# Window attention and a 3x3 convolution on one core: one pair of stacks, a new order of each engine's work, the affine step on VectorE

### Which function is being tuned?

```python
def _gn(v, G=32, eps=1e-05):
    g = v.reshape(B_, G, C_ // G, H_, W_)
    m = jnp.mean(g, axis=(2, 3, 4), keepdims=True)
    s = jnp.var(g, axis=(2, 3, 4), keepdims=True)
    return ((g - m) / jnp.sqrt(s + eps)).reshape(v.shape)

def _L0_conv_ref(x, ac_w, ac_b, qkv_w, proj_w, proj_b):
    g = (x * ac_w[None, :, None, None] + ac_b[None, :, None, None]) * x
    g = jnp.clip(g, 0.0, 6.0)
    qkv = jnp.einsum('bchw,dc->bdhw', g, qkv_w)
    ...
    attn = jnp.einsum('wnqd,wnkd->wnqk', q, k) * scale
    attn = jax.nn.softmax(attn, axis=-1)
    o = jnp.einsum('wnqk,wnkd->wnqd', attn, v)
    ...
    out = jnp.einsum('bchw,dc->bdhw', o, proj_w) + proj_b[None, :, None, None]
    return out

def _L1_conv_ref(inp, W, bias):
    out = jax.lax.conv_general_dilated(inp, W, window_strides=(1, 1), padding=((1, 1), (1, 1)), dimension_numbers=('NCHW', 'OIHW', 'NCHW'))
    return out + bias[None]
...
x = x + _L0_conv_ref(_gn(x), L0_conv_ac_w, L0_conv_ac_b, L0_conv_qkv_w, L0_conv_proj_w, L0_conv_proj_b)
x = x + _L1_conv_ref(_gn(x), L1_conv_W, L1_conv_bias)
```

### Which lines change?

There is one pair of stacks, `q_bd` and `k_pl`, each with three buffers, and both passes of the scores read it; `q_pl` and `k_bd` and their loads are gone (removed lines are mostly left out below; they stand in the listing). In the first pass the stationary side is now one head's half of `q_bd` and the moving side `k_pl`, so a block has 32 matmuls of 64 columns in place of 16 of 128. The stages have new leads (Q and K are projected and stacked three units ahead, the split g four), and the work of a unit stands in a new order on every engine; on TensorE each block of transposed scores comes ahead of the weighing of the block before it. `aff`, the affine step of the image, is a `tensor_scalar` on VectorE; it was an activation on ScalarE. Runs of the stages before and after the loop are longer by the larger leads.

```diff
-        q_pl = sb("q_pl", [P, TWO, HG, UT], F16)
-        k_bd = sb("k_bd", [P, TWO, HG, HJ, UT], F16)
-
-        k_pl = sb("k_pl", [P, TWO, HG, UT], F16)
-        q_bd = sb("q_bd", [P, TWO, HG, HJ, UT], F16)
+        k_pl = sb("k_pl", [P, BUFS, HG, UT], F16)
+
+        q_bd = sb("q_bd", [P, BUFS, HG, HJ, UT], F16)
 
...
 
...
+        def iterations(eng, b, one, late=None, at=1 - FIRST):
+
+            def live_at(i):
+                return lambda lead: 0 <= i + lead < UNITS
+            for i in range(-FIRST, FIRST):
+                if i == at and late:
                     late()
...
+                one(i, i % BUFS, live_at(i))
+            with eng.Fori(0, (UNITS - 2 * FIRST) // BUFS) as t:
+                for k in range(BUFS):
+                    one(t * BUFS + (FIRST + k), (FIRST + k) % BUFS, live_at(FIRST))
+            for i in range(UNITS - FIRST, UNITS + FIRST):
+                one(i, i % BUFS, live_at(i))
...
+                    def write(which, lo, hi, sent):
+                        after(sp, lo, n + 3)
+                        after(sp, hi, n + 3)
+                        to = stackd[m, which]
                         sp.dma_start(to[:, 0:2, :], qk[:, 2 * which:2 * which + 2, :]).then_inc(sent, 16)
                         sp.dma_start(to[:, 2, :], qk[:, 1 + which, :]).then_inc(sent, 16)
-
-                    def plain(to, src, event):
-                        rows = src.rearrange("(r g a) s t -> r (a s) g t", r=HR, g=HG)
+                    if live(1):
+                        mb = (m + 1) % BUFS
+                        after(sp, m_hi_done, n + 1)
+                        after(sp, m_lo_done, n + 1)
+                        after(sp, st_done, n + 1 - BUFS)
                         for r in range(HR):
...
+                            for k in range(2):
+                                at = 64 * r + ROWS + k
+                                sp.dma_start(q_bd[at:at + 1, mb, :, :, :].rearrange("o g j (p t) -> o (g j p) t", p=PAIRS),
+                                             m_pair[32 * r:32 * r + 32, k, :]).then_inc(m_in, 16)
+                    if live(3):
+                        after(sp, q_in, n + 2)
+                        after(sp, k_in, n + 2)
+                        write(0, q_lo_done, q_hi_done, q_sent)
+                        write(1, k_lo_done, k_hi_done, k_sent)
+                        after(sp, st_done, n + 3 - BUFS)
+                        after(sp, q_sent, n + 3)
+                        q_rows = stackd[m, 0].rearrange("(r g j d) s t -> r j (d s) g t", r=HR, g=HG, j=HJ)
                         for r in range(HR):
                             for j in range(HJ):
                                 at = 64 * r + HROWS * j
...
+                                sp.dma_start(q_bd[at:at + HROWS, m, :, j, :], q_rows[r, j]).then_inc(q_in, 16)
+                        after(sp, k_sent, n + 3)
+                        k_rows = stackd[m, 1].rearrange("(r g a) s t -> r (a s) g t", r=HR, g=HG)
                         for r in range(HR):
...
+                            sp.dma_start(k_pl[64 * r:64 * r + ROWS, m, :, :], k_rows[r]).then_inc(k_in, 16)
...
+                    if live(2):
+                        if peeled(i, -2) and b == 0:
+                            act.wait_ge(pool_set, 10)
+                        after(act, v_done, n + 2)
+                        after(act, pv_done, n + 2 - BUFS)
+                        for e in range(2):
+                            a.copy(v_columns(e, (m + 2) % BUFS), v_heads(e)).then_inc(v_out, 1)
+                    if live(3):
+                        after(act, k_done, n + 3)
+                        after(act, k_sent, n + 2)
+                        a.copy(qk[:, 2, :], ps[:, GB, :]).then_inc(k_hi_done, 1)
+                    if live(0):
+                        exps(n, 1)
+                    if live(1):
+                        after(act, mt_done, n + 1)
+                        after(act, m_in, n)
                         a.mul(m_pair[:, 0, :], ps[0:PAIRS * HEADS, M_B, 0:P], 1.0 / PAIR_MAX).then_inc(m_hi_done, 1)
...
+                    if live(3):
+                        after(act, q_done, n + 3)
+                        after(act, q_sent, n + 2)
                         a.copy(qk[:, 1, :], ps[:, GA, :]).then_inc(q_hi_done, 1)
-                    if "R" in on:
-                        after(act, proj_done, n - 2)
-                        after(act, x1_done, n - 3)
+                    if live(0):
+                        exps(n, 2)
+                        guesses(n, 0)
+                        exps(n, 3)
+                    if live(4):
+                        after(act, g32_done, n + 4)
+                        after(act, v_done, n + 4 - BUFS)
+                        a.copy(g_hi[:, (m + 4) % BUFS, :], g32).then_inc(g_hi_done, 1)
+                    if live(-1):
+                        after(act, proj_done, n - 1)
+                        after(act, x1_done, n - 2)
                         a.activation(res.rearrange("p (y n x) -> p n y x", y=WS, n=UW),
                                      ps[:, GB, :].rearrange("p (n y x) -> p n y x", y=WS, n=UW), ACT.Identity,
                                      scale=ws[:, R_RES:R_RES + 1], bias=vecs[:, 2:3]).then_inc(res_done, 1)
...
+                    if live(0):
+                        guesses(n, 1)
+                    if live(1):
+                        exps(n + 1, 0)
...
+                    if live(3):
+                        after(dve, gpre_done, n + 3)
+                        after(dve, g_lo_done, n + 2)
+                        v.tensor_scalar(g32.rearrange("p (n y x) -> p y n x", n=UW, y=WS),
+                                        gpre.rearrange("p (y n x) -> p y n x", y=WS, n=UW),
+                                        0.0, G_MAX, ALU.max, ALU.min).then_inc(g32_done, 1)
+                    if live(-1):
                         scale(n - 1, 0)
...
+                    if live(1):
+                        row_max(n + 1, 1)
+                    if live(4):
+                        row, col = pixels(i + 4)
+                        if peeled(i, -4):
+                            after(dve, x_lo_done, b * CUNITS - 1)
+                        after(dve, gpre_done, n + 3)
+                        v.tensor_scalar(aff.rearrange("p (r c) -> p r c", r=WS), img[:, bass.ds(row, WS), bass.ds(col, UCOL)],
+                                        cf[:, A_SLOPE:A_SLOPE + 1], cf[:, A_OFF:A_OFF + 1], ALU.mult, ALU.add).then_inc(aff_done, 1)
+                    if live(-4):
+                        row, col = pixels(i - 4)
+                        after(dve, x1_done, n - 4)
+                        v.bn_stats(st[:, bass.ds(i - 4, 1), :].rearrange("p a s -> p (a s)"),
                                    img[:, bass.ds(row, WS), bass.ds(col, UCOL)]).then_inc(bn_done, 1)
-                    if "C" in on:
-                        row_max(3)
-                    if "G" in on:
+                    if live(1):
+                        row_max(n + 1, 2)
+                    if live(-1):
+                        scale(n - 1, 1)
+                    if live(1):
+                        row_max(n + 1, 3)
...
+                    if live(1):
+                        after(dve, m_hi_done, n + 1)
+                        v.scalar_tensor_tensor(out=m_pair[:, 1, :], in0=ps[0:PAIRS * HEADS, M_B, 0:P], scalar=1.0 / PAIR_MAX,
+                                               in1=m_pair[:, 0, :], op0=ALU.mult, op1=ALU.subtract).then_inc(m_lo_done, 1)
+                    if live(3):
+                        after(dve, k_hi_done, n + 3)
+                        v.tensor_tensor(qk[:, 3, :], ps[:, GB, :], qk[:, 2, :], ALU.subtract).then_inc(k_lo_done, 1)
+                        after(dve, q_hi_done, n + 3)
+                        v.tensor_tensor(qk[:, 0, :], ps[:, GA, :], qk[:, 1, :], ALU.subtract).then_inc(q_lo_done, 1)
+                    if live(2):
+                        row_max(n + 2, 0)
...
-                    def scores(p):
-
-                        after(pe, max_done, n + 1, p)
+                    def scores(d, md, p):
+
+                        after(pe, max_done, d, p)
                         settle(pe)
                         for g in range(HG):
-                            for w in range(2):
-                                tok = slice((2 * p + w) * WIN, (2 * p + w + 1) * WIN)
-                                for r in range(HR):
-                                    rows = slice(64 * r, 64 * r + ROWS)
-                                    mm = t_.matmul(ps[64 * w:64 * w + 64, S_B + r, g * P:g * P + P],
-                                                   q_pl[rows, (m + 1) % TWO, g, tok], k_bd[rows, (m + 1) % TWO, g, :, tok],
-                                                   start=True, stop=True)
+                            for j in range(HJ):
+                                for w in range(2):
+                                    tok = slice((2 * p + w) * WIN, (2 * p + w + 1) * WIN)
```

(147 more changed lines are left out.)

111 lines of the change are left out of this document (16 added, 95 removed).

### What did one profiled run look like?

One profiled execution on the slowest core, in us unless ns is written; L12 is line 12 of the kernel. 1 busy time (PEld: TensorE's weight loads), 2 busy tenths in 40 slices (PEclk: granted clock), 3 DMA queues, 4 the chain that ended last, 5 costly groups with the idle time before them and its releaser, 6 DMA issues. The chain is left out here.

```text
span 1793.6 us, 62241 instructions
## 1 busy us (share of the span) xinstructions
PE 1177.2 (66%) x25315; PEld 686.1 (38%) x25315; DVE 990.1 (55%) x1379; ACT 824.8 (46%) x1231; POOL 578.0 (32%) x502
## 2 busy tenths in 40 slices
PE   1466666676567767587747665675766667657886
PEld 0244434444344444233314443443444444433332
DVE  7544444444454542699965543544444444418998
ACT  1345545455445553444424554454554555434443
POOL 4122322223222222466521232222231322225665
PEclk8568777777777775699965876776786777658999
DMA  5454544444454550022336453444453544400111
GB/s 207 118 134 126 136 114 115 110 125 125 121 119 114 133 134 22 1 94 100 106 115 161 133 132 103 121 113 107 123 133 97 132 116 127 110 2 12 58 47 71
DMA packets 169202, 191.30 MB, mean 107 GB/s; under 512 B 30208, under 2 KB 145280, under 8 KB 167936
## 3 DMA queue, kind: packets, MB, share of 16 engines
q1 hardware_dynamic: 168960, 187.58, 38.8%
HBM read 118.29 MB, written 67.11 MB: 103 GB/s over the span
## 5 line engine op out<-in xcount | busy, mean ns | idle before, releaser
L485 ACT ACTIVATE work<-ps,ws 128x1024 f32<-128x1024 f32 x256 | 283.9, 1109 | 319.4 <-PE ps L915 317.8
L693 DVE TENSOR_REDUCE m_all<-ps 128x16 f32<-128x1024 f32 x256 | 311.7, 1218 | 133.9 <-PE ps L899 133.7
L940 PE MATMUL ps<-work,v_ext 128*32 128x64 f32 x8192 | 216.1, 261 | 206.5 <-ACT work L485 202.1
L401 POOL TENSOR_TENSOR g_lo<-work,g_hi 128x512 f16<-128x512 f32 x64 | 74.4, 1162 | 673.8 <-ACT g_hi L525 673.8
L940 PEld LDWEIGHTS ps<-work,v_ext 128*32 128x32 f32 x8192 | 166.4, 134 | 248.1 <-issue 125.0
L395 POOL TENSOR_SCALAR work<-work 128x256 f32<-128x256 f32 x128 | 108.5, 848 | 349.5 <-DVE work L687 349.5
L948 PE MATMUL ps<-work,adds 128*32 128x128 f32 x4096 | 210.8, 334 | 0.0
L861 PE MATMUL ps<-work,c_hi 128*128 128x512 f16 x384 | 151.0, 393 | 68.3 <-DVE work L781 68.2
L719 DVE BATCH_NORM_STATS2 st<-img (+1 forms) x64 | 44.4, 694 | 252.7 <-POOL img L408 252.7
L572 ACT CAST work<-work 128x640 f16<-128x640 f32 x128 | 91.7, 718 | 144.4 <-DVE work L777 97.5
L781 DVE TENSOR_TENSOR work<-work 128x640 f16<-128x640 f32 x128 | 152.9, 1197 | 5.0 <-ACT work L572 4.6
(11 more groups left out here) (125 smaller groups left out, 2020.5 us busy)
## 6 DMA issues: line engine op xcount, KB each, us to landing
stack_scratch<-work SPq DMA_DIRECT2D x128, 256.0 KB, 2.2
k_bd<-stack_scratch SPq DMA_DIRECT2D x256, 96.0 KB
q_pl<-stack_scratch SPq DMA_DIRECT2D x128, 192.0 KB, 3.6
q_bd<-stack_scratch SPq DMA_DIRECT2D x256, 96.0 KB
k_pl<-stack_scratch SPq DMA_DIRECT2D x128, 192.0 KB, 4.9
stack_scratch<-work SPq DMA_DIRECT2D x128, 128.0 KB, 2.1
out_dram<-work SPq DMA_DIRECT2D x32, 512.0 KB, 2.7
img<-in_x_dram SPq DMA_DIRECT2D x8, 1024.0 KB, 13.8
```

Source lines behind the costliest of these rows:

```text
L485: a.activation(probs[:, p % 2, :], ps[:, ST_B:ST_B + 2, :].rearrange("p w t -> p (w t)"), ACT.Exp, scale=ws[:, R_EXP:R_EXP + 1]).then_inc( ...
L693: v.tensor_reduce(m_all[:, 0, :, p], ps[:, S_B:S_B + 2, :].rearrange("p r (a k) -> p (r a) k", k=WIN), AX.X, ALU.max).then_inc(max_done, 1)
L940: t_.matmul(ps[32 * k:32 * k + 32, PV_B + p // 2, at:at + WIN], v_pair(md, 2 * p + w, k)[:, 2 * HD * j:2 * HD * j + VC], probs[:, p % 2, c ...
```

### How long did it take before?

| | before |
|---|---|
| median of 3 runs | 1791.33 us (1789.05 to 1791.84) |
| profiled execution: time, span | 1795.36 us, 1793.6 us |
| TensorE, matmul busy | 1177.2 us (66%) |
| TensorE, weight load busy | 686.1 us (38%) |
| VectorE | 990.1 us (55%) |
| ScalarE | 824.8 us (46%) |
| GpSimd | 578.0 us (32%) |
| granted TensorE clock, mean | 0.757 |
| stacks loaded, KB and count | 96.0 x512, 192.0 x256 |

### Faster or slower?

Run time went down by 15.3%.

| | before | after |
|---|---|---|
| median of 4 (lowest to highest) | 1791.12 us (1789.05 to 1791.84) | 1517.1 us (1505.67 to 1524.13) |
| ratio, 95% interval | | 0.8466 (0.841 to 0.8521) |
| profiled execution: span | 1793.6 us | 1503.7 us |
| granted TensorE clock, mean | 0.757 | 0.900 |
| TensorE, matmul busy | 1177.2 us | 1079.2 us |

One run is left out of what follows, 1607.3 us with the dropped loads put back, as it lies 2.2% above the fastest of its kernel and so belongs to the chip's slower state; with it that kernel's median is 1582.9 us and the loads' cost the 66 us that later expectations speak of.

A forecast was written before the change was run, and what follows sets the result against it. The prediction took a ring of waits between TensorE and the exponential to bound the attention stage, with no engine full. 1791 us less 218 us plus 20 us gave 1593 us; predicted 1590 us, range 1510 to 1690.

The forecast's parts named there:

- the sum: Whole kernel: 1791 us less 218 us saved in the attention units plus 20 us for filling and emptying gives 1593 us.
- a ring of waits: Attention units: exponential waits for transposed scores queued behind a weighing that waits for the exponential before; 6.3 us a unit.
- two thirds of it to go: Attention units: of 6.3 us of TensorE waits, 4.2 us go; the rest stays in the maxima's round trip.
- less the 0.8 us: Attention units: split matmuls add 0.2 us in each of four score blocks, leaving 3.4 us gained a unit.
- I count nothing: Stack loads: half of them go, but no DMA stands among the large waits, so no gain was counted.
- Filling and emptying lengthen by 20 us: Start and end of each image: deeper leads add about 10 us, half a unit, 20 us in all.
- The other side: Attention stage: split matmuls cost 108 us, the maxima's round trip keeps the ring closed, 1919 us; slower had chance 0.07.

### Why was the prediction right, and where its sum was off?

The forecast was 1590 us (1510 to 1690), and 1517 us was measured: faster as forecast, inside the range near its low end, the gain 274 us where 198 us followed from the sum.

The main cause is TensorE's standing still in every unit of the attention stage, and its price was paid twice. The new order removes the waits on ScalarE and VectorE: of the 290 us between the two profiled executions, 192 are idle time of TensorE and 98 are shorter busy time. Two edits of the order made in the kernel before (each exponential's scores ahead of the weighing before it, and ScalarE's second guesses, the logarithm and exponential of the row sums, ahead of the next unit's first exponentials) gave 106 us (1682.5 us, against 1788.4 for the kernel before in those runs). They closed the wait ahead of the maxima's transpose (190.0 to 44.3 us) but hardly the one on the exponential (202.1 to 183.7 us, now ahead of the transposed scores); in the changed kernel that one is 7.3 us, and which of its other moves closed it wasn't tried apart. And a TensorE that stands still less is granted a higher clock, 0.900 in the mean against 0.757. In the kernel before, eight matmuls of 384 columns in each unit, which compute nothing, gave 102 us (1686.7 us), and the same eight of one column gave 4 us (1783.8 us). The two edits and such matmuls together gave 157 us (1630.7 us). The third part is the stacks: putting the dropped loads back into the changed kernel, into tiles that nothing reads, cost 60 us (1576.9 us). That is 217 of 271 us. The parts were measured in two kernels, so the sum is rough; the 54 us left would be the rest of the reordering with its longer leads, which wasn't tried apart.

That the time fell inside the range is in part luck. The sum left out two gains, the clock and the loads, and one loss, a new idle time of TensorE; these partly cancelled.

- "What bounds it is a ring of waits", 6.3 us a unit, two thirds of it to go: right in kind, too small in size. The waits on ScalarE and VectorE ahead of the attention blocks, 138.4 us in 440, became 4.2 us in 400, so nearly all of them went. TensorE's idle time, though, fell only by 2.97 us a unit (6.86 to 3.89), not by the 4.2 forecast, because a new wait came in: idle time with no releaser, 92.6 us in 400, 3.7 us a unit.
- The step that failed is the cost side of the unit's sum, "less the 0.8 us". It was charged for the score blocks, split into twice as many matmuls of half the columns, and measured 0.03 us a block at most (0.417 to 0.445 us at the upper level of the clock), 0.1 us a unit. The price was scaled from the pace of the V rows, 48 matmuls with 128 rows of weights in 0.95 us; a score block's matmuls have 48 rows and did not keep that pace. Why not wasn't tried.
- No term for the clock stood in the sum. TensorE's busy time fell by 0.88 us a unit instead of rising by 0.8. The trace before had the evidence: the same first half of a weighing took 0.65 us in some places and 1.08 us in others, and the transpose behind the 3 us wait ran at 444 to 472 ns in all 64 units (273 in the median after the change). The Trainium skill, page "TensorE: Matmul & The Clock Gate", section "What's actually happening", says that idling takes the array from 2.4 to 1.2 GHz and that lasting work brings it back. The trace agrees: over 120 to 560 us the eight wide matmuls raised the granted clock from 0.76 to 0.85, and the eight of one column left it at 0.75.
- "I count nothing" for the stack loads: wrong by 60 us. TensorE's waits for DMAs in the trace before were 19.4 us over the whole run, and with the loads put back into the changed kernel they are 18.9 us (8.0 without them); 39 us more show as idle time with no releaser and 35 us as longer busy time, of 83.5 us between the two profiled executions.
- The affine step was given no value of its own, rightly: back on ScalarE the kernel took 1514.6 us.
- "Filling and emptying lengthen by 20 us": not seen. The first transpose stands at 77.4 us where it was 76.0, the time between the two images' transposes is 241.1 us where it was 253.8, and the time after the last is 203.5 where it was 219.9.
- The other side (the maxima's round trip keeps the ring closed, 1919 us) didn't occur: the transpose's wait fell from 190.0 us to 1.6. Part of it would have lived on with the second guesses left late: that brought 75.0 us of the wait back and cost the changed kernel 61 us (1578.0 us).

### What carries over to other kernels?

Where TensorE waits in every round, price the wait twice: once as idle time and once as the lower clock of what follows it. A handful of matmuls that compute nothing, put where it waits, with the same number of one-column ones as the control, tells what the clock alone is worth. In a queue, put the instruction that feeds the other engine ahead of the one that uses its last answer, and look where the wait went: it can move to the next instruction. When the waits are gone, look at idle time with no releaser: the engine's own supply of instructions may be the next bound, and transfers that nobody waits for can pay there.

### What did the runs show of the hardware?

Useless work made a kernel faster: 8 x 384 columns a unit, 1788.4 to 1686.7 us; 8 x 1 column at the same place gave 1783.8 us. The same instructions took 0.65 us at the upper level of the clock and 1.08 us at the lower (32 matmuls of a weighing), 0.42 and 0.64 us (a score block).

TensorE's instructions come in blocks, and in the changed kernel they come too late. Of 104 distances between pauses inside blocks of matmuls, 89 are an exact multiple of 256 instructions; each pause is 1.5 us in the median, 169 us in all. A piece of the changed kernel's timeline (start, length, idle before):

```profile
428.43 0.22 PE L871 MATMUL ps<-k_pl,q_bd 48*64 48x64 f16 x5
430.23 0.41 PE L871 MATMUL ps<-k_pl,q_bd 48*64 48x64 f16 x27 [1.58 <-issue]
```

One block of 32 matmuls under one wait is cut after the fifth, with nothing to wait for. The Trainium skill, page "Runtime: NRT & Kernel Launch", section "Instruction fetch mechanics", says that an engine's instructions are brought in by blocks of 256 and that crossing a block is mostly hidden. The trace agrees on the 256; hidden it was in the kernel before, which had one such pause, but not in the changed one. The DMA packets of the trace show what the pauses wait for. Queue q8 ("instruction") brings 250 packets of 16,384 bytes, and each of the 105 pauses ends 1.2 to 1.7 us after one of them has landed; landings are some 4 us apart in the attention stage, so by chance about one pause in eight would end there.

A turn of the loop costs idle time with no releaser too, 3.7 to 5.0 us at each of 14 turns in the changed kernel, 58 us in all. The kernel before had six units a turn where the changed one has three, so it paid 26 us at 6 turns. With six units a turn in the changed kernel the turns cost 23 us, but the pauses inside blocks grew to 115 and 201 us, and the sum of idle time with no releaser stayed (223.0 us against 225.2). With the stack loads back there were 118 pauses and 209 us, which fits transfers that compete with the fetch: the instruction packets took 1.19 us in the median there and 1.12 us in the changed kernel. But they took 1.16 us with the second guesses late and the loads gone, so the competition stays unproven. Fewer instructions for TensorE, such as whole score blocks of 16 matmuls, would test it; it wasn't tried.
